# P.V of the batch before, moved between O and Wo in TensorE's order

## What was changed

The block `if crossing:` with P.V of batch c moves up, from the end of the step to between the transposes of XN and the wait for the copy of O. No other engine's program changes, and no work is added or left out.

```diff
@@ the tensor engine's program, in the loop over t @@
                     for k in range(KC):
                         last = pe.transpose(bank(z, 1)[:, k * T:(k + 1) * T], XN[:, z, k * P:(k + 1) * P], ident[0:T, 0:T])
                     last.then_inc(S("nt_pe"), 1)
+                if crossing:
+                    pe.wait_ge(S("pt_ev"), c + 1)
+                    pe.wait_ge(S(f"cn_in{c % 2}"), 32 * (c // 2 + 1))
+                    for j, s0, w in S2T:
+                        last = mm(bank(c, 1)[0:T, :], PT[c % 2][0:w, j, :], CN[c % 2][0:w, j, :], j == 0, j == len(S2T) - 1)
+                    last.then_inc(S("pv_pe"), 1)
                 if solving:
                     pe.wait_ge(S("ot_ev"), a + 1)
...
                     for k in range(KC):
                         last = mm(bank(z, 3)[0:T, 0:E], NT[:, k, :], Wr[:, k, :], k == 0, k == KC - 1)
                     last.then_inc(S("lg_pe"), 1)
-                if crossing:
-                    pe.wait_ge(S("pt_ev"), c + 1)
-                    pe.wait_ge(S(f"cn_in{c % 2}"), 32 * (c // 2 + 1))
-                    for j, s0, w in S2T:
-                        last = mm(bank(c, 1)[0:T, :], PT[c % 2][0:w, j, :], CN[c % 2][0:w, j, :], j == 0, j == len(S2T) - 1)
-                    last.then_inc(S("pv_pe"), 1)
```

## The program it belongs to

```python
# attention: the states S are summed per token, O comes from them
x = x + O @ Wo.T + bo                           # O: (8, 100, 512)
# cross-attention, keys and values are both ctx (8, 722, 512)
q = layernorm(x)
logits = einsum('bqd,bkd->bqk', q, ctx) * 512 ** -0.5 + mask * NEG
x = x + einsum('bqk,bkd->bqd', softmax(logits), ctx)      # P.V
# experts: y = layernorm(x), n = rmsnorm(y) * norm_w, router logits = n @ Wr.T,
# then the two best of 8 experts per token
```

## Where the time went without the edit

| what | value |
|---|---|
| time, median of 3 runs | 1098.95 us (1096.65 to 1104.07) |
| the profiled execution: its time / its span | 1096.23 us / 1094.2 us |
| mean granted clock of TensorE, share of full speed | 0.884 |
| busy, share of the span: TensorE / VectorE / ScalarE / GpSimd | 79% / 50% / 33% / 17% |
| the loop of the third phase | about 299 to 543 us of the span |
| TensorE busy in the stretch 320 to 520 us | 22.16, 22.51, 22.26, 22.74, 23.15, 22.96, 21.85, 22.56 us of each 25 us |
| its granted clock in the same stretches | 0.80, 0.86, 0.88, 0.99, 1.00, 0.86, 1.00, 0.86 |

### One profiled run, no edit

The page is one execution under the profiler, slowest core; times in us unless marked ns, Lnnn a source line. Parts: engine busy times, 40 slices in busy tenths (PEclk is TensorE's granted clock), DMA queues, the critical chain, the costliest instruction groups (busy, mean ns, idle before and its releaser), DMA issues.

```text
span 1094.2 us, 14510 instructions
## 1 busy us (share of the span) xinstructions
PE 867.0 (79%) x5680; PEld 662.7 (61%) x5680; DVE 549.9 (50%) x718; ACT 359.0 (33%) x567; POOL 181.2 (17%) x155
## 2 busy tenths in 40 slices
PE   3936799980479988989600989999999999999970
PEld 2413355540445555555300989999989999989960
DVE  4536659999323344343373674163273612163734
ACT  2332142140022323333332573162263521153620
POOL 0019945000221100011035000000000000000005
PEclk9968699995588889898755889999999999999995
DMA  8704640000876556451078586064083800064606
GB/s 319 300 0 137 191 112 1 1 0 18 211 214 191 160 167 174 139 165 47 0 238 323 166 305 212 19 230 136 29 266 122 297 27 19 19 190 165 230 20 180
DMA packets 93119, 157.07 MB, mean 144 GB/s; under 512 B 32594, under 2 KB 65362, under 8 KB 92938
## 3 DMA queue, kind: packets, MB, share of 16 engines
q1 hardware_dynamic: 86170, 139.99, 40.2%
q0 software_dynamic: 6032, 16.27, 4.6%
q10 hardware_dynamic: 864, 0.10, 0.1%
HBM read 123.45 MB, written 32.87 MB: 143 GB/s over the span
## 4 chain that ended last, share of the span: by engine, by line
PE 53%; DVE 17%; DMA 5%; issue 4%; ACT 4%; POOL 4%; DVEq 0%; POOLq 0%; SPq 0%; ACTq 0%
PE PS L430 49%; DVE TM L965 6%; DVE MI L966 4%; DMA ST<-in_GU 2%; POOL XGd L400 2%; PE PS L676 2%; POOL YG L423 1%; DVE GWL L1095 1%; DVE BC L1024 1%; DVE DWL L1095 1%; ACT GWH L843 1%; PE PS L605 1%; ACT UU L786 1%; DMA Bd<-BB 1%; DMA BC<-Bd 1%
## 5 line engine op out<-in xcount | busy, mean ns | idle before, releaser
L430 PE MATMUL PS<-GWH,XTH 128*128 128x384 f32 (+1 forms) x576 | 191.2, 332 | 2.9 <-DVE XTL L1090 1.5
L430 PE MATMUL PS<-GWH,XTL 128*128 128x384 f32 (+1 forms) x576 | 187.4, 325 | 0.0
L430 PE MATMUL PS<-GWL,XTH 128*128 128x384 f32 (+1 forms) x576 | 187.1, 325 | 0.0
L1107 DVE TENSOR_TENSOR HH<-HH,PS 128x384 f32<-128x384 f32 x72 | 37.3, 518 | 163.8 <-ACT HH L850 163.8
L430 PEld LDWEIGHTS PS<-GWH,XTH 128*128 128x128 f32 x576 | 110.5, 192 | 6.5 <-issue 6.1
L1095 DVE TENSOR_TENSOR GWL<-ST,GWH 128x1536 fp32r<-128x1536 f32 (+1 forms) x64 | 101.8, 1621 | 18.5 <-ACT GWH L843 17.8
L430 PEld LDWEIGHTS PS<-GWL,XTH 128*128 128x128 f32 x576 | 110.6, 192 | 0.4
L430 PEld LDWEIGHTS PS<-GWH,XTL 128*128 128x128 f32 x576 | 110.4, 192 | 0.0
L843 ACT ACTIVATE GWH<-ST 128x1536 fp32r<-128x1536 f32 (+1 forms) x64 | 86.5, 1379 | 31.2 <-DMA ST<-in_GU 21.0
L850 ACT ACTIVATE HH<-PS 128x384 f32<-128x384 f32 x72 | 33.2, 461 | 151.0 <-PE PS L430 150.9
L430 PE MATMUL PS<-DWH,HTH 128*128 128x512 f32 x198 | 81.0, 409 | 1.0 <-DVE HTL L1100 0.9
(11 more groups left out here) (206 smaller groups left out, 1416.0 us busy)
## 6 DMA issues: line engine op xcount, KB each, us to landing
ST<-in_GU SPq DMA_DIRECT2D x48, 768.0 KB, 6.5
ST<-in_DN SPq DMA_DIRECT2D x24, 768.0 KB, 6.2
CT<-in_ctxT SPq DMA_DIRECT2D x8, 1444.0 KB, 11.1
CN<-in_ctx SPq DMA_DIRECT2D x8, 1280.0 KB
ST<-in_GU SPq DMA_DIRECT2D x16, 512.0 KB, 5.2
XGd<-ZR SPq DMA_DIRECT2D x7, 768.0 KB, 17.3
YGd<-ZR SPq DMA_DIRECT2D x7, 768.0 KB, 18.5
Ed<-EB SPq DMA_DIRECT2D x8, 625.0 KB
```

The source lines that it names most:

```text
L430: return pe.matmul(o, l, r, start=start, stop=stop)
L1107: tt(HH[c % 2][:, 0:w], HH[c % 2][:, 0:w], PS[2 * (c % 2) + 1][:, 0:w], ALU.mult).then_inc(S("h_done"), 1)
```

## Measured

The kernel now needs 1.7% more time.

| | before | P.V between O and Wo |
|---|---|---|
| median of 4 runs each | 1097.80 us (1096.20 to 1104.07) | 1119.11 us (1113.64 to 1120.66) |
| ratio, with its 95% interval | 1 | 1.0174 (1.0121 to 1.0228) |
| profiled execution: time / span | 1096.23 / 1094.2 us | 1119.72 / 1117.7 us |
| mean granted clock | 0.884 | 0.875 |

The kernel got slower by about 21 us. The forecast was 1104 us with a range to 1110; the time lies beyond the range and on the side that had a chance of 0.11. Ratios leave out a run more than 1.5% above the fastest of its kernel; among all runs of this document that is one, of 1105.12 us, of the last experiment.

What follows compares the result with a forecast made beforehand. TensorE was taken as the limit in the third phase, so only its waits count. The terms 5.3 + 2.3 - 1.7 - 0.6 gave +5.3 us on 1099, so 1104 us, range 1099 to 1110.

Steps and rivals of the forecast that it cites:

- the side that had a chance of 0.11: Whole kernel: slower by over 1%, if TensorE's granted clock falls more often; chance 0.11.
- one small wait: Ahead of Wo: P.V fills only the wait for ScalarE's copy of O, 0.62 us in the first step with P.V.
- P.V's own result: Behind P.V: its consumers start about 2 us later, but have slack.
- Wo's end moves back: Start of the next step: VectorE's 2.75 us chain to normalized X is uncovered, next products start 0.9 us later.
- The same chain behind the last Wo: Step after the last Wo: no first block covers the chain, transposes at about 522.0 and not 519.71, +2.3 us.
- Step 2: One of the six steps said to pay for the uncovered chain, +0.9 us each.
- The gain in the last step with P.V: Step after the last Wo: P.V no longer stands behind the logits and their wait for NT; some 1.7 us back.
- Six steps pay that, +5.3 us: Loop steps: the uncovered chain from Wo to normalized X delays the next products 0.9 us in each of six.
- The mechanism: New idle microsecond of each step makes TensorE's clock fall more often; four such steps add 10 us, 1114 us; chance 0.11.

Runs made afterwards that it cites:

- the last experiment: The changed kernel with P.V divided: four of six products between O and Wo, two behind the router's logits; 1091.97 us, 0.9944 of before.

## Afterwards

### Why the kernel got slower, and why the prediction was wrong

The main cause, shown in both directions: with P.V ahead of Wo, nothing of length stands between Wo and the transposes of the normalized X, so TensorE waits 1.08 us (1.71 and 2.20 us in two of seven steps) for VectorE at the start of each step, and behind six of the seven waits its granted clock is 0.50 to 0.53 for some 6.5 us, about the lower of its two levels (0.50, 1.2 of 2.4 GHz). In the loop TensorE idles 7.4 us more and is busy 14.0 us more on the same matmuls; together 21.4 of the 23.5 us between the two profiled executions, and the medians lie 21.3 us apart (1097.80 and 1119.11). With the wait filled by useless matmuls the changed kernel took 1105.80 us; with a wait of 1.39 us put into six steps of the old order, the old kernel took 1120.98 us. The Trainium skill, "TensorE: Matmul & The Clock Gate", Part 1, says that the lower clock is the default and that recent activity of TensorE releases the full one. The trace agrees in most steps: in step 7 it was 1.00 from 503.80 to 510.23 us, of which TensorE was busy 5.35 us and then waited, and 0.50 behind the wait (510.23 to 516.80 us). Step 5, with 5.34 us of busy time and the same wait of 1.08 us, kept 1.00.

Point by point:

- That the change removes no work and fills only one small wait, the 0.62 us for O's copy in the first step with P.V, was right: that wait is gone, and the other steps had none. P.V's own result is taken about 2 us later (2.13 us behind the next step's first block, before 0.11), and no wait of TensorE is put down to it, as was forecast.
- That Wo's end moves back, VectorE's chain is uncovered and TensorE waits about a microsecond in steps 3 to 7 was right: 1.08 us of new wait, 0.27 us of an old one gone; +0.8 us where 0.9 was forecast. The same chain behind the last Wo was put at +2.3 us; the wait there was 2.20 us.
- Step 2 was put at 0.9 us like the others. Its wait was 1.71 us, since step 1 has no logits behind Wo to cover a part.
- The gain in the last step with P.V, where it no longer stands behind the router's logits, was put at 1.7 us. P.V now starts 0.05 us behind ScalarE's last copy and not 1.8 us behind it: right.
- The step that failed: "Six steps pay that, +5.3 us", and the sum of +5.3 us built on it. It priced an idle time by its length, at an unchanged clock. Idle time in the loop grew by 7.4 us, where the whole sum had 5.3; the 14.0 us of slower work had no term in the sum. In steps 2 to 7, five of six stretches behind the wait took 6.3 to 6.6 us and not 3.9, +12.8 us together, and the step without Wo had its sixteen score matmuls in 7.35 us and not 5.10. Step 1 adds 2.9 us by chance, as both kernels wait there. In the later part of steps 1 to 8, from W to P.V, Wo and the logits, TensorE was busy 7.2 us less than before (102.8 against 110.0 us; 2.0 of it in the step without Wo, whose logits now run behind the end of the stretch), and so the sum comes to about 14 us.
- The mechanism was named, as the way to end slower, at 1114 us, but taken to fall in four steps with 2.5 us each and given a chance of 0.11. The price of one fall was right (2.3 to 2.6 us). Its likelihood was not: it came in six of the seven places. The trace of before had evidence to weigh: in five of steps 1 to 7 (1, 2, 3, 5 and 7) the clock fell in the part from W to Wo, which has waits of 0.6 to 1.5 us; Wo then took 4.31 to 6.12 us and not 3.68. At that rate the seven new waits give five falls, 12.5 us on the forecast of 1104: about 1117, an estimate, and a guess from another place in the step.

How rough such a rate is, the same trace shows in two neighbouring steps of the kernel before, 3 and 4:

```profile
388.52 1.01 PE L611 MATMUL PS<-ident,PR 100*128 100x100 f32 x6
390.73 1.56 PE L430 MATMUL PS<-BC,Kt 100*32 100x100 f32 x32 [1.20 <-DVE BC L1024]
392.94 4.99 PE L430 MATMUL PS<-Wo,TR 128*100 128x512 f32 x8
...
418.55 0.73 PE L611 MATMUL PS<-ident,PR 100*128 100x100 f32 x6
420.76 0.89 PE L430 MATMUL PS<-BC,Kt 100*32 100x100 f32 x32 [1.47 <-DVE BC L1024]
422.28 3.68 PE L430 MATMUL PS<-Wo,TR 128*100 128x512 f32 x8
```

The middle row of each is the product with W behind the wait for VectorE, which masks W. In step 3 the transposes of P, ahead of that wait, are already slow (1.01 us and not 0.73), so the wait did not begin the fall; in step 4 the same wait is longer, 1.47 us, and nothing behind it is slow. The length of the last wait alone does not decide.

What stays open: why one wait is followed by a fall and an equal one is not (step 5 of the changed kernel: 1.08 us, no fall; the 1.7 us wait of step 1, in both kernels: scores at 2.06 us before, 3.92 after). Each kernel has one profiled execution, so how often a fall comes at one place from run to run is not known. No run moved the same wait by a part of a step, which could tell whether its place in time decides. The gain of the kernel with P.V divided (four products ahead of Wo, two behind the logits) is small, 1091.97 against 1097.04 us, and its runs scatter over 18 us; which of its parts brings it was not separated.

### What to carry to other kernels

Work that stands behind the last input of another engine's chain is a cover. Before it is moved ahead, compare the chain's length with what is left as cover: here 2.75 us against one block and the logits. Where TensorE's clock already falls among short waits, price a new wait of about a microsecond at its own length plus, with a good chance, one fall (here 1.08 + about 2.6 us, in most steps); and read the busy time for an unchanged number of matmuls as well as the waits. If work has to move, move as much as leaves the chain covered: four of six products ahead and two behind took 1091.97 us, all six ahead 1119.11.

### What was not expected of the hardware

Idle times of 1.08 us (four of five) and of 1.71 us (step 2) were followed by 6.3 to 6.6 us at a granted clock of 0.50 to 0.53, in a loop in which TensorE is busy 87% of the time (222.15 of 254.94 us). In the old order with a wait of 1.39 us, the scores behind it were slow in all six steps (3.72 to 3.93 us and not 2.06). One or two extra products of 512 columns (1.10 us for one) in place of the idle time kept it away in all six steps from 2 to 7, and with them TensorE did more work in less time: 1105.80 and not 1119.11 us.
